# Coefficients block by block, other places for keys, flag and weight recurrence, and a split first step in a fused graph-network kernel

### Which function is being tuned?

```python
x = layernorm(x + L0(x, adj))   # (x + relu(conv(relu(conv(x))))) / 2, conv = x@w_loop + adj@(x@w_neigh) + b
x = layernorm(x + L1(x, adj))   # h = x@fc.T + b; 8 Euler steps:
                                # h += dt*(alph*0.5*(adj@h - h) + h@w_eff - h + x0)
x = layernorm(x + L2(x, adj))   # concat of 7 terms @ W; row sums of adj and of softmax(relu(nv1@nv2))
x = layernorm(x + L3(x, adj))   # edge attention over 256 edges, segment softmax, segment sum, @ W_out
return x
```

### Which lines change?

`alpha` and `order` move on VectorE from behind the last `hlo` to the place behind `chk`, ahead of `own.0`; `own.1` goes ahead of the `h1` sums. On TensorE `chk` and `v` move ahead of the first-layer products `n1hi`; `chk` is one product instead of four. `neg_n` (GpSimd) is made ahead of `w2` and `fc`. The recurrence `sv.5` to `sv.3` runs between `neigh2` and the first transpose. `neigh2` on VectorE, `t1`, `g.0` and `init` become stages of one block each. The high products of the first step are split into `hia` (blocks 0 and 1), which goes ahead of the coefficients `g0.2`, `g0.3`, and `hib` (blocks 2 and 3); the unrounded start value is copied later (`first`). `q.2` and `soft.0` go behind `g.1.1`.

```diff
 ORDER = {
-    "tensor": """awake.0.13 loop.0 z.0 bt.0 bt.1 awake.0.2 z.1 bt.2 awake.0.1 bt.3 loop.1 n1hi.0 rrow n1hi.1 chk v n1mid
-        n1low n1lo.0 n1lo.1 pw0 pair2.0 pw1 sv.6 pair2.1 neigh2 q.0 pw2 sv.5 awake.1.1 t1.0 sv.4 q.1 g.0.0 sv.3 t1.1
-        sv.2 q.2 sv.1 g.0.1 sv.0 hi.7 soft.0 g.1.0 lo.7 g.1.1 hi.6 lo.6 q.3 hi.5 soft.1 g.2.0 lo.5 g.2.1 hi.4 edges
...
-    "scalar": """w1 xt.0 bh.0 rdiag.0 xt.1 bh.1 z.0 bh.2 bt.0 bt.1 z.1 bt.2 bt.3 rdiag.1 rdiag.2 rdiag.3 rrow w2 mean lowt v
-        sig h1.0.0 h1.0.1 pw0 vc.1 nv h1.1.0 h1.1.1 pw1 sv.6 z2 triple vc.2 vc.3 vc.4 q.0 rstd.0.0 sv.5 norm.0.0
-        t1.0 sv.4 vc.5 q.1 rstd.0.1 norm.0.1 sv.3 vc.6 t1.1 sv.2 vc.7 vc.8 q.2 sv.1 sv.0 init soft.0 g.7 even.0 g.6
...
-    "vector": """r.0 same.0 r.1 r.2 r.3 bh.3 z.0 same.1 same.2 same.3 z.1 chk own.0 h1.0.0 h1.0.1 hlo.0.0 own.1 hlo.0.1
-        h1.1.0 h1.1.1 hlo.1.0 hlo.1.1 alpha order z2 neigh2.0 stats.0.0 chain.0.0 neigh2.1 norm.0.0 stats.0.1
-        chain.0.1 t1.0 norm.0.1 t1.1 rank.0 init t.7 soft.0 g.7 t.6 recip.0 g.6 t.5 rank.1 soft.1 g.5 t.4 recip.1
...
-    "gpsimd": """const const2 nodes w1 xt.0 const3 xt.1 wd w2 fc negn nv apad q.0 q.1 q.2 g.7 g.6 q.3 g.5 l2sum g.4 q.4 rows
+    "tensor": """awake.0.13 loop.0 z.0 bt.0 bt.1 awake.0.2 z.1 bt.2 v bt.3 loop.1 chk n1hi.0 rrow n1hi.1 n1mid n1low n1lo.0
+        n1lo.1 pw0 sv.6 pair2.0 pw1 pair2.1 neigh2 sv.5 q.0 sv.4 pw2 sv.3 awake.1.1 t1.0 t1.1 q.1 g0.0 sv.2 g0.1
+        t1.2 t1.3 sv.1 hia g0.2 g0.3 sv.0 hib g.1.0 lo.7 g.1.1 q.2 soft.0 hi.6 lo.6 q.3 hi.5 soft.1 g.2.0 lo.5 g.2.1
...
+    "scalar": """w1 xt.0 bh.0 rdiag.0 xt.1 bh.1 z.0 bh.2 bt.0 bt.1 rdiag.1 sig z.1 bt.2 bt.3 rdiag.2 rdiag.3 v vc.1 w2 rrow
+        mean lowt nv h1.0.0 h1.0.1 pw0 sv.6 h1.1.0 h1.1.1 z2 pw1 triple vc.2 vc.3 vc.4 sv.5 q.0 rstd.0.0 sv.4
+        norm.0.0 sv.3 t1.0 t1.1 q.1 rstd.0.1 vc.5 norm.0.1 vc.6 sv.2 vc.7 vc.8 t1.2 t1.3 sv.1 init.0 init.1 init.2
+        init.3 sv.0 first g.7 q.2 soft.0 even.0 g.6 q.3 rowsum.0 g.5 soft.1 edges g.4 even.1 q.4 rowsum.1 g.3
...
+    "vector": """r.0 same.0 r.1 r.2 r.3 bh.3 z.0 same.1 same.2 same.3 z.1 chk alpha order own.0 own.1 h1.0.0 h1.0.1 hlo.0.0
+        h1.1.0 hlo.0.1 h1.1.1 hlo.1.0 hlo.1.1 z2 conv.0 conv.1 y0.0 y0.1 stats.0.0 chain.0.0 conv.2 conv.3 norm.0.0
+        y0.2 y0.3 stats.0.1 chain.0.1 t1.0 t1.1 norm.0.1 t1.2 t1.3 init.0 init.1 rank.0 init.2 init.3 t.7 g.7 soft.0
+        t.6 recip.0 g.6 t.5 rank.1 soft.1 g.5 t.4 recip.1 g.4 t.3 turn g.3 t.2 g.2 t.1 picked weights g.1 login t.0
...
+    "gpsimd": """const const2 nodes w1 xt.0 const3 xt.1 wd negn w2 fc nv apad q.0 q.1 q.2 g.7 g.6 q.3 g.5 l2sum g.4 q.4 rows
...
-        Q_BANK = (5, 6, 1, 3, 3)
-
-        SV_BANK = (0, 0, 0, 0, 0, 4, 4)
+        Q_BANK = (5, 6, 3, 3, 3)
+
+        SV_BANK = (2, 7, 0, 0, 0, 4, 5)
...
-            def t1(h):
-
-                for j in range(2):
-                    ac.wait_ge(pe_done, pe[f"t1.{h}", j])
-                    copy(TH[:, :, block_of(2 * h + j)], turned(j), bias=1.0).then_inc(act_done, 1)
-
-            def init():
+            def t1(a):
+
+                ac.wait_ge(pe_done, pe[f"t1.{a}", 0])
+                copy(TH[:, :, block_of(a)], turned(a % 2), bias=1.0).then_inc(act_done, 1)
+
+            def init(a):
+                ac.wait_ge(pe_done, pe[f"g0.{a}", 0])
+                copy(gH[0][:, a], two_q(a)[:, 0]).then_inc(act_done, 1)
+
+            def first_g():
                 for a in range(NB):
-                    ac.wait_ge(pe_done, pe[f"g.0.{a // 2}", a % 2])
-                    copy(gH[0][:, a], two_q(a)[:, 0]).then_inc(act_done, 1)
+                    ac.wait_ge(dve_done, dve[f"init_lo.{a}", 0])
                     copy(g[0][:, a], two_q(a)[:, 0]).then_inc(act_done, 1)
...
             def chk():
                 dv.wait_ge(pe_done, pe["low", 0])
-                done(V.tensor_scalar(inexact[:, :], ps[0:1, 2, 0:1], 0.0, None, ALU.is_gt))
+                done(V.tensor_reduce(inexact[:, :], ps[0:1, 2, 0:NB], AX, ALU.max))
...
 
-            def neigh2(h):
-                dv.wait_ge(pe_done, pe["neigh2", h])
-                for a in (2 * h, 2 * h + 1):
-                    dv.wait_ge(dve_done, dve["loop2", a])
-                    done(V.scalar_tensor_tensor(flat(F[:, a]), wide(a), r[:, a:a + 1], flat(F[:, a]), ALU.mult, ALU.add))
-                for a in (2 * h, 2 * h + 1):
-                    dv.wait_ge(dve_done, dve[f"conv2.{h}", a % 2])
-
-                    dv.wait_ge(act_done, act["x_3", a])
-                    done(V.scalar_tensor_tensor(X[:, a], F[:, a], 0.0, X[:, a], ALU.max, ALU.add))
-
-            def t1(h):
-                for j in range(2):
-                    mine = block_of(2 * h + j)
-                    dv.wait_ge(act_done, act[f"t1_hi.{h}", j])
-                    done(V.scalar_tensor_tensor(TL[:, :, mine], turned(j), 1.0, raw(TH[:, :, mine]), ALU.add, ALU.subtract))
-
-            def init():
+            def conv(a):
+                dv.wait_ge(pe_done, pe["neigh2", a // 2])
+                dv.wait_ge(dve_done, dve["loop2", a])
+                done(V.scalar_tensor_tensor(flat(F[:, a]), wide(a), r[:, a:a + 1], flat(F[:, a]), ALU.mult, ALU.add))
+
+            def y0(a):
+                dv.wait_ge(dve_done, dve[f"conv2.{a}", 0])
+                dv.wait_ge(act_done, act["x_3", a])
+                done(V.scalar_tensor_tensor(X[:, a], F[:, a], 0.0, X[:, a], ALU.max, ALU.add))
+
+            def t1(a):
+                dv.wait_ge(act_done, act[f"t1_hi.{a}", 0])
+                done(V.scalar_tensor_tensor(TL[:, :, block_of(a)], turned(a % 2), 1.0, raw(TH[:, :, block_of(a)]),
+                                            ALU.add, ALU.subtract))
+
+            def init(a):
+                dv.wait_ge(act_done, act[f"init_hi.{a}", 0])
+                done(V.tensor_tensor(gL[0][:, a], two_q(a)[:, 0], raw(gH[0][:, a]), ALU.subtract))
+
+            def addend_of(s):
+
                 for a in range(NB):
-                    dv.wait_ge(act_done, act["g.8", a])
-                    done(V.tensor_tensor(gL[0][:, a], two_q(a)[:, 0], raw(gH[0][:, a]), ALU.subtract))
-
-            def addend_of(s):
-
-                for a in range(NB):
...
-                pt.wait_ge(dve_done, dve["z_lo.1", 0])
+                pt.wait_ge(act_done, act["bt.1", 0])
                 pt.wait_ge(pool_done, pool["const", 0])
-                done(products(ps[:, 7, 0:D], [(w_t_d[:, :], w_t), (ident[:, :], ident_v[:, :])]))
+                done(products(ps[:, 1, 0:D], [(w_t_d[:, :], w_t), (ident[:, :], ident_v[:, :])]))
...
                 if k == EULER_STEPS - 2:
-                    pt.wait_ge(act_done, act["v4", 0])
+                    pt.wait_ge(dve_done, dve["own.1", 0])
                     before = dt_diag[:, :]
                 else:
                     pt.wait_ge(act_done, act[f"sv.{k + 1}", 0])
                     before = SV[:, k + 1, :]
-                if k == 4:
-                    pt.wait_ge(dve_done, dve["conv2.0", 1])
+                if k == 5:
+                    pt.wait_ge(act_done, act["v4", 0])
+                elif k == 4:
+                    pt.wait_ge(dve_done, dve["conv2.1", 0])
+                elif k == 1:
+                    pt.wait_ge(act_done, act["vc.8", 0])
+                elif k == 0:
+                    pt.wait_ge(dve_done, dve["t1_lo.2", 0])
                 done(products(ps[:, SV_BANK[k], 0:D], [(dt_diag[:, :], VC[:, EULER_STEPS - 1 - k, :]),
...
-                done(products(ps[0:1, 2, 0:1], [(ones[:, 0:1], unlike[:, a:a + 1]) for a in range(NB)]))
+                done(products(ps[0:1, 2, 0:NB], [(ones[:, 0:1], unlike)]))
...
+            def t1(a):
                 pt.wait_ge(dve_done, dve["loop2", 1])
-                transposed(0, h)
+                normalized(pt, 0, a)
+                if a >= 2:
+                    pt.wait_ge(dve_done, dve[f"t1_lo.{a - 2}", 0])
+                for b in range(GB):
+                    last = T.transpose(turned(a % 2)[:, b, :], X[:, a, b, :], ident[:, :])
...
+            def g0(a):
+
+                pt.wait_ge(pool_done, pool["q_lo.0", 0])
+                if a == 0:
+                    pt.wait_ge(act_done, act["sv.5", 0])
+                elif a == 2:
+                    pt.wait_ge(act_done, act["q.1", 0])
+                elif a == 3:
+                    pt.wait_ge(act_done, act["sv.1", 0])
+                pt.wait_ge(dve_done, dve[f"t1_lo.{a}", 0])
+                coefficient_products(0, a)
 
...
+            def first_hi(ms):
+                by_b_hi(gH[0], lambda m: (f"init_hi.{m}", 0), (("conv2.1", 0), ("conv2.3", 0)), ms)
+
+            def hia():
+                first_hi((0, 1))
+
+            def hib():
+                first_hi((2, 3))
```

(80 more changed lines are left out.)

18 lines of the change are left out of this document (8 added, 10 removed).

### What did one profiled run look like?

The page is one execution under the profiler, slowest core; times in us unless marked ns, Lnnn a source line. Parts: engine busy times, 40 slices in busy tenths (PEclk is TensorE's granted clock), DMA queues, the critical chain, the costliest instruction groups (busy, mean ns, idle before and its releaser), DMA issues.

```text
span 134.9 us, 2510 instructions; the slowest of 8 cores (133.2 to 134.9 us)
## 1 busy us (share of the span) xinstructions
PE 118.4 (88%) x814; PEld 105.8 (78%) x814; DVE 99.5 (74%) x301; ACT 68.7 (51%) x194; POOL 56.3 (42%) x84
## 2 busy tenths in 40 slices
PE   4979998879299899999999999999979999599920
PEld 4968767768199789999999998999869968366910
DVE  0279629999935289979969797998968994477382
ACT  3267748651457456391649384051474873531252
POOL 7298050750101200644566799949995020000000
PEclk9999999999959999999999999999999999999997
DMA  3999800000000000000000130000000000000004
GB/s 74 226 289 311 277 15 0 2 7 0 0 0 2 5 0 0 5 0 0 0 7 0 59 101 0 0 0 5 0 2 0 7 0 0 0 0 0 0 0 155
DMA packets 2478, 5.23 MB, mean 39 GB/s; under 512 B 288, under 2 KB 928, under 8 KB 2464
## 3 DMA queue, kind: packets, MB, share of 16 engines
q1 hardware_dynamic: 2160, 4.40, 11.3%
q0 software_dynamic: 160, 0.52, 1.3%
q10 hardware_dynamic: 144, 0.13, 0.3%
HBM read 4.53 MB, written 0.52 MB: 37 GB/s over the span
## 4 chain that ended last, share of the span: by engine, by line
PE 71%; DVE 10%; ACT 7%; POOL 4%; DMA 4%; issue 3%; POOLq 0%; DVEq 0%
PE ps L1115 17%; PE ps L1294 12%; PE ps L1308 11%; PE ps L1347 11%; PE ps L1137 7%; DMA x_pack<-in_x_pack 4%; PE ps L1442 3%; PE ps L1430 2%; POOL TL L412 2%; DVE stats L852 2%; PE ps L1241 2%; PE ps L1325 1%; DVE z2L L838 1%; ACT z2H L526 1%; DVE X L893 1%
## 5 line engine op out<-in xcount | busy, mean ns | idle before, releaser
L440 POOL TENSOR_TENSOR gL<-g,gH 128x256 fp32r<-128x256 f32 x21 | 16.3, 804 | 17.8 <-ACT gH L526 17.7
L1294 PE MATMUL ps<-gH,BTH 128*128 128x256 f32 x128 | 17.4, 288 | 0.7 <-ACT gH L526 0.6
L1294 PEld LDWEIGHTS ps<-gH,BTH 128*128 128x128 f32 x128 | 15.9, 191 | 1.2 <-ACT gH L526 1.1
L1308 PE MATMUL ps<-gL,BTH 128*128 128x256 f32 x128 | 16.7, 283 | 0.0
L1308 PEld LDWEIGHTS ps<-gL,BTH 128*128 128x128 f32 x128 | 16.0, 191 | 0.1
L526 ACT ACTIVATE gH<-g 128x256 fp32r<-128x256 f32 x28 | 10.9, 414 | 9.4 <-DVE g L920 8.9
L920 DVE SCALAR_TENSOR_TENSOR g<-ps,cols,addend 128x256 f32<-128x256 f32 x28 | 12.2, 479 | 3.8 <-PE ps L1308 3.3
L914 DVE SCALAR_TENSOR_TENSOR addend<-g,cols,ps 128x256 f32<-128x256 f32 x32 | 13.2, 470 | 0.0
L1347 PE MATMUL ps<-QH,TH 128*128 128x256 f32 (+1 forms) x40 | 11.7, 293 | 0.0
L1347 PE MATMUL ps<-QL,TH 128*128 128x256 f32 (+1 forms) x40 | 11.5, 288 | 0.0
L1137 PE MATMUL ps<-BTH 128*128 128x512 f32 x44 | 11.4, 396 | 0.0
(11 more groups left out here) (268 smaller groups left out, 316.5 us busy)
## 6 DMA issues: line engine op xcount, KB each, us to landing
adj_sb<-in_adj SPq DMA_DIRECT2D x4, 256.0 KB, 6.3
x<-in_x SPq DMA_DIRECT2D x1, 512.0 KB, 9.8
nv<-in_nv_pack SPq DMA_DIRECT2D x1, 512.0 KB, 10.4
l_pack<-in_l_pack SPq DMA_DIRECT2D x1, 512.0 KB, 10.7
x_pack<-in_x_pack SPq DMA_DIRECT2D x1, 384.5 KB, 4.8
x_pack<-in_x_pack SPq DMA_DIRECT2D x1, 256.0 KB, 6.8
w_pack<-in_w_pack SPq DMA_DIRECT2D x1, 256.0 KB, 7.8
out_x<-X SPq DMA_DIRECT2D x1, 256.0 KB, 2.4
```

What stands on the lines that cost most here:

```text
L440: G.tensor_tensor(gL[new][:, a], g[new][:, a], raw(gH[new][:, a]), ALU.subtract).then_inc(pool_done, 1)
L1294: T.matmul(wide(a), BTH[:, m, block_of(a)], z[:, m], start=m == 0 and a % 2 == 0, stop=False, skip_group_check=True)
L1308: last = T.matmul(wide(a), BTH[:, m, block_of(a)], zl[:, m], start=False, stop=a % 2 == 1 and m == NB - 1, skip_group_check=True)
```

### How fast was the old version?

| what | value |
|---|---|
| median of 3 runs | 136.31 us (136.29 to 136.39) |
| profiled execution, its own time | 136.74 us |
| its span on the slowest core (others) | 134.9 us (133.2 to 134.9) |
| TensorE products busy | 118.4 us, 88% |
| VectorE / ScalarE / GpSimd busy | 74% / 51% / 42% |
| chain that ended last | TensorE 71%, VectorE 10%, ScalarE 7% |

### Did it help?

New time over old: 0.9842, so faster.

The changed kernel took 134.08 us (133.98 to 134.55) against 136.35 us of the kernel before in the same runs: ratio 0.9842, 95% interval 0.9812 to 0.9871. One of the four executions of the kernel before took 140.13 us and is left out of the ratio. The change gains 2.3 us, or 1.6%. The forecast was 130.4 us, with a range from 128.6 to 132.6 us, so the time lies above the range.

What follows compares the result with a forecast made beforehand. Up to 47 us the kernel was taken as bound by handovers, not TensorE alone; 4.2 + 0.5 + 1.5 + 1 = 7.2 us, less 0.7 and 0.6, gave 5.9 us net: 130.4 us, range 128.6 to 132.6.

Steps and rivals of the forecast that it cites:

- the split of the first step: First step of TensorE: splitting it hides ScalarE's copies behind products; the 47.08 us start and 2.48 us block become two blocks, about 1 us net.
- Start of z2's low parts: VectorE's step factors and edge keys move into its 2.72 us flag wait; low parts start at about 24.4 instead of 28.64 us: 4.2 us.
- First normalization: Second half of conv and y0, partly behind the normalization's statistics, brings it forward 0.5 us more; first transposes from 36.54 to about 31.8 us.
- Clock in front and second transposes: Recurrence fills TensorE's 2.44 us wait: full clock and another 1.5 us by the second transposes, 41.94 to about 35.6 us.
- q.2 and the softmax logits (soft.0) just ahead of the second step: These now precede the second step, and GpSimd makes q.2's low part before the step's low parts: about 0.7 us new wait.
- 0.6 us off for stalls of the block-by-block order: Deduction of another 0.6 us for stalls that block-by-block handovers add.
- Flag and weight products out of TensorE's way: With these out of TensorE's path and own.1 out of the h1 chain, the second layer-0 product pair ends some 2 us earlier.
- What is won arrives unchanged: From 55 us on TensorE is full, so what is won in front arrives there unchanged.
- its way to the slower side: In-order places make TensorE wait block by block in start and first step; clock halves once more, half of 3.4 us: about 138 us, slower 0.03.

### Why was the prediction wrong?

The main cause of the measured gain is one move: the step factors and edge keys of VectorE, taken out from behind the h1 split, where they collided with GpSimd, and put into a wait for the flag. Alone in the old kernel this move gave 134.34 us against 136.68 us, and with it alone undone the changed kernel took 136.73 us, no better than the old one (ratio 1.0022). Why the gain was 2.3 us and not the 5.9 us forecast: on cores with full clock the other parts of the change brought 2.4 us more than this move by the second transposes, but by the score 1.5 us of that was given back, nearly all within the first steps, and on the slowest core the clock fell late in the program. Two steps of the forecast failed in kind and not only in size: the split of the first step, put at 1 us gained, cost 1.2 us, and what was won in front did not arrive unchanged at the end. With the split and the place of the logits both undone the kernel took 132.66 us, so these two explain part of the shortfall and not all of it.

The forecast gave "same", a change under 2%, a chance of 0.01. The gain of 1.6% is clear of the noise but under that bound, so the outcome is the one that had been given 0.01.

- **Start of z2's low parts, 4.2 us forecast: right.** On cores with full clock they start 4.56 us earlier, counted from the first layer's first products. The keys alone bring 2.38 us of it, and the change without them 1.46 us. The cause is as forecast. Against GpSimd's operations a 128x4 VectorE operation took 1.14 us and the key row 1.41 us; in the flag's wait they took 0.62 and 0.42 us. Even there the 128x4 operation ended, at 17.16 us, with an operation of GpSimd that ran from 16.40 to 17.14 us; where GpSimd stood idle it took 0.17 us. The z2 operation, which reads one input from PSUM, took 1.66 us for four both beside GpSimd's operations on the node vectors (changed kernel) and behind them (kernel before). The Trainium skill, SBUF — State Buffer, section SBUF: two separate sides, calls the port pair that the two engines share an exclusive lock for the whole instruction, which a VectorE operation with two SBUF inputs or in a two-port mode needs against GpSimd. The rows agree with it, the key row having two such inputs; in which mode the 128x4 operations ran no row shows.
- **First normalization, 0.5 us more: nearly.** The lead at the first transposes is 4.82 us, so 0.26 us more.
- **Clock in front and second transposes, 1.5 us: only as the clock.** The half clock at 35 to 42 us was there on four of the old kernel's eight cores, and from first to second transposes they took 5.40 us with it (core 1) and 4.24 us without (core 4): 1.2 us. It is gone in the changed kernel, on all cores. But it is gone with the keys alone too, and on cores with full clock the recurrence won nothing between the transposes (4.24 us before, 4.46 us after). The slowest core's second transposes came at 36.49 us, where about 35.6 us had been forecast.
- **The split of the first step, 1 us gained forecast: wrong in sign.** With the high products of blocks 0 and 1 moved back behind the coefficients the changed kernel took 132.87 us instead of 134.08 us. The forecast looked at TensorE's wait of 0.64 us for ScalarE's copies. With the split that wait stayed, ahead of the first piece; in one piece behind the coefficients it is gone. What ends last there is the chain from the last coefficients over the start values of blocks 2 and 3, the unrounded copies and the addend to the next coefficient products (g.1.0). Eight products (1.0 us) and their own wait (0.64 us) ahead of the coefficients push this whole chain back, and TensorE waits for it at 42.88 us. In one piece the first low products start 1.34 us earlier.
- **q.2 and the softmax logits (soft.0) just ahead of the second step, 0.7 us given back forecast: too small, and the wrong wait.** The logits share a PSUM bank with q.2 and so wait 0.84 us for ScalarE to copy it; behind that, the high parts of the next step come late (0.34 us). With soft.0 alone back in its old place the time was 132.96 us, 1.1 us less. Only then did the wait that I forecast, 0.5 us for GpSimd's low parts behind q.2's, appear. With both the logits and the first step put back the lead at the score grows by 1.84 us, from 3.03 to 4.87 us (by 1.28 us with the first step alone, by 1.19 us with the logits alone). The lead of 6.2 us at the first low products was also partly postponed work: q.2 and soft.0, which had stood ahead of them, came behind (about 0.9 and 0.5 us of TensorE by the old timeline, from 43.08 and 49.40 us).
- **0.6 us off for stalls of the block-by-block order: not seen as such.** Between the transposes the new order costs 0.22 us; the losses that were found have other causes.
- **Flag and weight products out of TensorE's way: right behind the first products, but their price ahead of them was not in the sum.** The products behind the second pair of first-layer products start 9.09 us after the first instead of 11.23 us (cores 5 and 4), 2.1 us earlier, where some 2 us had been forecast. But the flag's product now stands ahead of the first products. Its product waits up to 0.73 us for the comparison. The first products start 0.5 us later on the mean of 8 cores. That the flag is the cause is read from the traces alone; no run put it back, and the weight product v was moved ahead of them too.
- **"What is won arrives unchanged": wrong for the slowest core.** Until the shares of the last layer it held (lead 3.97 us at the last step but one, 3.87 us at the shares). Then the clock fell to 1.2 GHz on five of the profiled execution's eight cores, and the same products took 1.6 us longer. Cores without the fall ended at 130.4, 130.9 and 131.5 us, those with it at 131.9 to 132.7 us. In the other three executions a single core had such a low mean clock (0.977 or 0.978), and it was the slowest each time, 0.7 to 1.1 us behind the next. The old kernel's profile has no such fall on any core. The forecast had one more half-clock stretch, at half of 3.4 us, only as its way to the slower side, and not in the sum. With the keys alone moved, the one execution without a low mean clock on any core took 133.14 us and the other three 134.30 to 134.88 us.

The sum from the rows for the slowest core: 3.0 us of stages up to the score, plus 1.2 us of clock in front, minus 0.5 us of flag, minus 1.6 us of clock at the end, is 2.1 us; measured 2.3 us.

What triggers the late fall stays open. It is not decided by TensorE's two longest gaps in the last layer: with idle products in both the changed kernel took 134.36 us, and three of eight cores still fell. Cores that run the same program differ in it. It came, on one to five cores of eight, in all six profiled kernels whose early half clock was gone, and also in the changed kernel with only the keys back in their old place, on two cores that had no early half clock; no core of the eight profiles shows both. The Trainium skill, TensorE: Matmul & The Clock Gate, Part 1: The HAM clock gate, says that the same kernel has its clock change at a different place from run to run, depending on the phase at the start of the kernel. The trace agrees in so far as five cores of the changed kernel fell between 119.2 and 120.3 us and three with the same list did not; the phase itself no row shows.

### What carries over to other kernels?

Look first for work of one engine that stands on the path only because of its place in the list, and that another engine's work makes two to three times as long (the step factors and keys, first to last operation, took 4.7 us in the old place and 2.1 us in the new one, on cores 1 and 4); moving it into a wait was worth the whole result. Before splitting a block of products to start it earlier, follow the chain that ends last behind it, here the coefficients and the addend, and ask what the early half pushes back. A lead measured in the middle of a program counts only after the work that was postponed is subtracted, and where the slowest of eight cores is the metric, a half-clock stretch on one of them can set the time, as in three of the changed kernel's four executions.

### What did the runs show that was not expected?

- A VectorE operation of 128x4 elements took 1.14 to 1.16 us while GpSimd ran its operations on the node vectors, but its neighbours of the same size, which fell between two of these operations or ahead of them, took 0.16 to 0.18 us. The z2 operation with an input in PSUM was not lengthened (1.66 us for four in both cases).
- The half clock of the front disappeared on all eight cores by moving 2 us of VectorE work, with no product added; a half-clock stretch of about 3.4 us appeared near 120 us instead, on five cores of eight in the changed kernel and three of eight with the keys alone.
- Filling TensorE's gaps of 0.80 and 0.69 us did not keep the clock: on core 0 it fell at about 119.5 us with TensorE 79% to 100% busy in each microsecond from 111 us on.
